# Second attention of the next four batches interleaved with the dense experts of the current four

## The chip, the cores and the metric

The kernel runs on one core of one Trainium2 chip. The metric is the device time of one execution in microseconds (us), as the median of several runs. The engines are called by their names in the profile: PE (TensorE), PEld (its weight loads), DVE (VectorE), ACT (ScalarE), POOL (GpSimd) and SP (SyncE, which here only issues DMAs).

## The reference

For 32 batches of 128 tokens with 128 features, and a context of 120 rows each, two layers are applied. Each layer adds a cross attention of the normalised input and then a mixture of experts of the normalised input:

```
x = x + attention0(layernorm(x), ctx)     # 16 heads
x = x + experts0(layernorm(x))            # 8 experts, the best 2 of each token, hidden size 512
x = x + attention1(layernorm(x), ctx)     # (z + softmax(q k) v) @ Wo.T + bo, one head
x = x + experts1(layernorm(x))            # below

# experts1, z = layernorm(x) as rows of tokens
aff = z @ centroids.T                                  # 64 experts
top = the 8 largest of aff + bias;  w = sigmoid(aff[top]), divided by their sum
out = silu(z @ Ws_up) @ Ws_down + sum over e of cw[:, e] * (silu(z @ W_up[e]) @ W_down[e])
```

The gates `cw` are zero outside the eight experts that a token chose. The kernel computes all 64 experts (hidden size 64 each) for every token and multiplies by the gates: this is what "dense experts" means below.

## The kernel before, in words

The program has six stages, each a block of its own that every engine leaves before the next begins: loads; `attention0` (up to about 400 us of the profile); `experts0` (about 423 to 634 us); `attention1` (634.6 to 849.7 us); `experts1` (849.7 to 1264.1 us).

**How work is ordered.** Nothing is scheduled automatically. Every engine has its own list of instructions and runs it strictly in order; semaphores join them. In the first four stages the helper `pipeline(eng, pieces, n, lead)` (L91) writes an engine's order: at step t each piece `(lag, work)` handles item t - lag, the first `lead` steps are written out and the rest is a loop of two steps per pass. A wait in a piece holds up every piece behind it on that engine.

**experts0** (L763). 40 tiles of 256 tokens, sorted by expert. Per tile PE does 24 matmuls of 256 columns (L852 to L854), two transposes (L838) and 24 matmuls of 128 columns (L871); ACT gelu (L901) and high parts (L893, L910); DVE products (L951), remainders (L941, L957) and the output with its bias (L965); POOL one remainder (L881). SP issues for every tile, in this order: rows (`load_rows`, L792), the up bias (`load_up_bias`, L798), the down bias (`load_out_bias`, L804) and the store of finished rows (`store_rows`, L809). Three of the four first read an address from a table. `load_up_bias` waits for the products of two tiles before, `store_rows` for the output; DVE at L965 waits for the store of two tiles before, as `yt` has two buffers.

**attention1** (L971). One batch at a time, in a software pipeline of nine steps. POOL gathers the two expert rows of every token (L1033, two indirect DMAs a batch); DVE combines them into `X` (L1076), takes statistics (L1084, L1092); POOL makes the reciprocal deviation (L1024, L1026); DVE normalises (L1100); PE turns (L1298) and projects q and k (L1303, L1304), ACT copies with bias (L1246, L1247); PE makes scores (L1310); DVE the maximum (L1107), ACT the exponential (L1254); PE turns the probabilities (L1316), attends (L1321), turns (L1327) and projects the output (L1332); DVE adds it to `X` (L1140). The second normalisation follows (L1146 to L1161, POOL L1024 and L1026 again), then the transpose (L1338), f16 high and low parts of the input of the experts (L1269, L1166), affinities (L1343), the choice of eight and the gates (L1182 to L1224, with a reciprocal of 64 elements at L1206), and their transpose into `CWT` (L1349, L1285). Most PE work here is f32: a matmul of 128 columns is a pair of instructions, a transpose a single one. In the same loop SP, ACT and DVE bring and split 1/32 of the weights of the dense experts per batch (L1015, L1274, L1172).

**experts1** (L1354). Eight groups of four batches (512 tokens). A group has 32 steps of two experts each and a step 33 for the shared expert. In step f PE spreads the gates (`psW`, L1404), computes the up projection as three f16 matmuls of 512 columns (L1413 to L1415) and the down projection of step f - LAG (L1423 to L1425, LAG = 3). ACT does silu (L1466) and the high part of the gated product (L1472); DVE the gated product (L1503) and its remainder (L1507). `psU` has three banks: `up(f)` waits for the silu of f - 3. The gates of step f wait for the product of f - 2. L1428 is the shared expert's down projection; the four transposes L1435 and the addition L1513 give the output, which SP stores. Group 0 is written out, groups 1 to 7 are a loop.

## Time and profile before

| | us |
|---|---|
| median of 3 runs (lowest to highest) | 1266.52 (1263.28 to 1267.07) |
| the profiled execution: its own time | 1266.1 |
| its span, first to last instruction | 1264.1 |
| PE busy, share of the span | 1018.7 (81%) |
| DVE busy | 989.4 (78%) |
| ACT busy | 751.6 (59%) |
| POOL busy | 400.8 (32%) |
| mean granted PE clock | 0.836 of full |

The profiled execution lasts 2.0 us longer than its span. How to read the views: a page of the profile gives busy time per engine and per group of instructions; the view of windows gives it for chosen stretches, with the granted PE clock as a share of 2.4 GHz (1.00 is 2.4 GHz, 0.50 is 1.2 GHz); the timeline lists single instructions with start and duration; the chain that ended last follows the end of the kernel back through what released each instruction. Matmuls overlap in the pipeline, so their durations are longer than the distance between their starts.

### The profile page before, as it was taken

The numbers are of one execution on the slowest core, as the hardware profiler recorded it, in microseconds if no ns is written. First come the engines' busy times: TensorE is split into PE (matmuls) and PEld (weight loads), VectorE is DVE, ScalarE is ACT, GpSimd is POOL, SyncE is SP. The second block draws the span as 40 slices with busy tenths as digits, with TensorE's granted clock in tenths as the row PEclk, the third lists the DMA queues.
The fourth block names the chain that finished last, engine by engine and source line by source line (L and its number), as shares of the span: only waits on it lengthen the run. The fifth ranks groups of instructions, "written<-read, shape, count | busy, mean of one in ns | idle before, by whom it ended". The sixth has DMA issues, their size and how long they took to land. (4 is left out here: it accounts for less than half of the span.)

```text
span 1264.1 us, 33727 instructions
## 1 busy us (share of the span) xinstructions
PE 1018.7 (81%) x8280; PEld 641.3 (51%) x8281; DVE 989.4 (78%) x3267; ACT 751.6 (59%) x1829; POOL 400.8 (32%) x629
## 2 busy tenths in 40 slices
PE   3887777787761489888747776769999999999998
PEld 1555555555541377777635555544444444444443
DVE  3799888888876466666659999988788888888886
ACT  2777666666663365566434444337777777777775
POOL 3456556555533122222277666620000000000000
PEclk9988778778865699999965555559999999999999
DMA  5111111111000222222221111100000000000000
GB/s 156 35 31 40 38 34 32 33 37 37 13 14 15 66 56 64 72 64 67 69 92 47 38 41 42 39 9 1 9 1 8 0 8 8 0 8 5 3 8 9
DMA packets 67797, 42.66 MB, mean 34 GB/s; under 512 B 12897, under 2 KB 65185, under 8 KB 67617
## 3 DMA queue, kind: packets, MB, share of 16 engines
q1 hardware_dynamic: 63648, 33.65, 9.6%
q0 software_dynamic: 4096, 8.40, 2.3%
q8 instruction: 23, 0.38, 0.1%
q14 instruction: 30, 0.24, 0.1%
HBM read 29.40 MB, written 12.62 MB: 33 GB/s over the span
## 5 line engine op out<-in xcount | busy, mean ns | idle before, releaser
L1503 DVE TENSOR_TENSOR hid<-psum,act_out 128x512 f32<-128x512 f32 x256 | 176.9, 691 | 69.3 <-ACT act_out L1466 69.3
L1466 ACT ACTIVATE act_out<-psum 128x512 f32<-128x512 f32 x256 | 152.8, 597 | 109.1 <-PE psum L1415 103.2
L1507 DVE TENSOR_TENSOR hid_lo<-hid,hid_hi 128x512 f16<-128x512 f32 x256 | 174.3, 681 | 5.1 <-ACT hid_hi L1472 5.1
L1472 ACT ACTIVATE hid_hi<-hid 128x512 f16<-128x512 f32 x256 | 159.0, 621 | 0.0
L852 PE MATMUL psum<-x_hi,w 128*128 128x256 f16 x320 | 88.6, 277 | 21.0 <-issue 19.7
L881 POOL TENSOR_TENSOR hid_lo<-hid,hid_hi 128x512 f16<-128x512 f32 x40 | 46.3, 1159 | 167.0 <-ACT hid_hi L910 167.0
L1404 PE MATMUL psum<-CWT,sel 128*128 (+1 forms) x256 | 97.6, 381 | 1.2 <-PEq L976 0.6
L1423 PE MATMUL psum<-hid_hi,W_hi 128*128 128x512 f16 x256 | 97.1, 379 | 0.5 <-DVE hid_lo L1507 0.5
L1413 PE MATMUL psum<-XT_hi,W_hi 128*128 (+1 forms) x256 | 97.5, 381 | 0.0
L1414 PE MATMUL psum<-XT_hi,W_lo 128*128 (+1 forms) x256 | 97.5, 381 | 0.0
L1415 PE MATMUL psum<-XT_lo,W_hi 128*128 (+1 forms) x256 | 97.5, 381 | 0.0
L1424 PE MATMUL psum<-hid_hi,W_lo 128*128 128x512 f16 x256 | 97.0, 379 | 0.0
L1425 PE MATMUL psum<-hid_lo,W_hi 128*128 128x512 f16 x256 | 97.0, 379 | 0.0
L605 ACT ACTIVATE e<-psum 120x512 f32<-120x512 f32 x128 | 75.1, 589 | 25.3 <-PE psum L712 24.9
L853 PE MATMUL psum<-x_hi,w 128*128 128x256 f16 x320 | 88.6, 277 | 0.0
L854 PE MATMUL psum<-x_lo,w 128*128 128x256 f16 x320 | 88.3, 276 | 0.0
L951 DVE SCALAR_TENSOR_TENSOR hid<-psum,b_up,y 128x256 f32<-128x256 f32 x160 | 74.2, 477 | 13.6 <-ACT y L901 11.8
L910 ACT ACTIVATE hid_hi<-hid 128x512 f16<-128x512 f32 x80 | 50.2, 627 | 57.7 <-PE psum L871 36.4
L375 DVE TENSOR_REDUCE mx<-psum 128x4 f32<-128x480 f32 x128 | 77.6, 647 | 7.3 <-PE psum L697 7.0
L901 ACT ACTIVATE y<-psum,b_up 128x256 f32<-128x256 f32 x160 | 72.3, 465 | 17.5 <-PE psum L854 17.5
L301 POOL DMA_INDIRECT xs<-sent,slot x64 | 66.0, 1031 | 44.5 <-DVE slot L485 30.2
L1033 POOL DMA_INDIRECT got<-ys,idx x64 | 66.8, 1044 | 39.2 <-DVE idx L1064 20.1
(244 smaller groups left out, 2637.6 us busy)
## 6 DMA issues: line engine op xcount, KB each, us to landing
xt<-xs SPq DMA_DIRECT2D x40, 128.0 KB, 2.2
ys<-yt SPq DMA_DIRECT2D x40, 128.0 KB, 2.7
w<-in_w_up SPq DMA_DIRECT2D x32, 128.0 KB, 2.1
stage<-in_w SPq DMA_DIRECT2D x32, 128.0 KB, 2.1
b_out<-in_b_down SPq DMA_DIRECT2D x40, 64.0 KB, 2.8
X<-in_x SPq DMA_DIRECT2D x4, 512.0 KB, 7.1
w<-in_w_down SPq DMA_DIRECT2D x32, 64.0 KB, 1.9
out_x<-res SPq DMA_DIRECT2D x8, 256.0 KB, 2.2
```

Source lines behind the costliest of these rows:

```text
L852: T.matmul(to, hi, x_hi[:, p, :], start=True, stop=False)
L1404: T.matmul(psW[f % 2][:, :], g.sel[:, P * f:P * f + P], weight, start=True, stop=True)
L1413: T.matmul(psU[f % 3][0:rows, :], hi, x_hi, start=True, stop=False)
L1414: T.matmul(psU[f % 3][0:rows, :], lo, x_hi, start=False, stop=False)
L1415: T.matmul(psU[f % 3][0:rows, :], hi, x_lo, start=False, stop=True).then_inc(up_done, 1)
L1423: T.matmul(psO[:, :], g.W1_hi[:, at:at + P], hid_hi[:, f % 4, :], start=f == 0, stop=False)
L1424: T.matmul(psO[:, :], g.W1_lo[:, at:at + P], hid_hi[:, f % 4, :], start=False, stop=False)
L1425: T.matmul(psO[:, :], g.W1_hi[:, at:at + P], hid_lo[:, f % 4, :], start=False, stop=False).then_inc(down_done, 1)
L1466: nc.scalar.activation(to, psU[f % 3][0:rows, :], ACT.Silu, scale=1 / (X_SCALE * W_SCALE)).then_inc(silu_ready, 1)
L1472: nc.scalar.activation(hid_hi[:, f % 4, :], hid[:, f % 4, :], ACT.Copy).then_inc(high_ready, 1)
L1503: V.tensor_tensor(hid[:, f % 4, :], psW[f % 2][:, :], act_out[:, f % 2, :], ALU.mult).then_inc(hid_ready, 1)
L1507: V.tensor_tensor(hid_lo[:, f % 4, :], hid[:, f % 4, :], hid_hi[:, f % 4, :], ALU.subtract).then_inc(low_ready, 1)
```

## The change

1. `attention1` and `experts1` become one stage, `layer1`, written out without loops. Its attention handles four batches per instruction where it can (512 columns), otherwise four instructions in a row. For i from -1 to 7 and f from 0 to 32 every engine does, in this order: step f of the dense experts of group i (if i is at least 0), its pieces of the attention of group i + 1 ("attention": from the transposed probabilities to `CWT`), and its pieces for group i + 2 ("prepare": combination, first normalisation, q and k, scores, exponential). POOL gathers for group i + 3. Before the loop group 0 is prepared by itself; the pass i = -1 has no experts.
2. The gates of step f are spread in step f + 1, after the up projection of f + 1. LAG goes from 3 to 7, the buffers of the product from 4 to 8. The remainders (`low`) go to POOL in three of four steps, and stay on DVE in the fourth.
3. Loading and splitting the weights of the dense experts moves into `experts0`, in 40 parts of 208 columns instead of 32 parts of 256: a fifth piece of every step of SP, and one more of ACT and of DVE. The copy of the gather's indices, the mask of the choice and a separate low part of the gates are gone; the factor 2048 moves from the low gates into the combination weights.
4. PSUM: the output sum's transposes share the two banks of the gates; the attention has two banks of its own, and ACT uses two functions with different tables (silu, exponential) in turn: `aff_exp` at f = 19 and `exponential` at f = 28.

The core of the diff (8 columns of indentation are cut; the bodies of the attention's pieces do what the lines named above do):

```diff
-W_PART = 2 * NFT * P // NB
...
+W_PART = 208
...
+stage = sb("stage", [P, 2, W_PART])
+weights_in, w_high, w_split = [sem("weights_in_even"), sem("weights_in_odd")], sem("w_high"), sem("w_split")
...
+    def load_weights(h, p):
+        j = 2 * h + p
+        wait_free(sp, w_split, j, 2)
+        sp.dma_start(stage[:, p, :], g.d_w1[:, ds(W_PART * j, W_PART)]).then_inc(weights_in[p], 16)
+    pipeline(sp, [(0, load_rows), (1, load_up_bias), (5, load_out_bias), (7, store_rows), (5, load_weights)], NT, 8)
...
+    def weights_high(h, p):
+        j = 2 * h + p
+        act.wait_ge(weights_in[p], 16 * h + 16)
+        A.activation(g.W1_hi[:, ds(W_PART * j, W_PART)], stage[:, p, :], ACT.Copy, scale=W_SCALE).then_inc(w_high, 1)
+    pipeline(act, [(1, gelu(0)), (2, high(1)), (1, gelu(1)), (0, x_copy), (1, gelu(2)), (1, high(0)), (1, gelu(3)), (4, weights_high)], NT, 4)
...
+    def weights_low(h, p):
+        j = 2 * h + p
+        dve.wait_ge(w_high, j + 1)
+        V.scalar_tensor_tensor(g.W1_lo[:, ds(W_PART * j, W_PART)], stage[:, p, :], W_SCALE, g.W1_hi[:, ds(W_PART * j, W_PART)],
+                               ALU.mult, ALU.subtract).then_inc(w_split, 1)
...
+                   (4, down_bias), (4, weights_low)], NT, 6)
...
+def layer1(nc, g):
...
+LAG = 7
+BUF = 8
...
+psW, psU, psO, psA, psB = g.bank[0:2], g.bank[2:5], g.bank[5], g.bank[6], g.bank[7]
+psA16 = psA.bitcast(F16)
...
+def gate_slot(i, f):
+    return f if i == 0 else NFT + NS * (i - 1) + f
+
+def sum_slot(i):
+    return gate_slot(i + 1, NFT) if i + 1 < NG else gate_slot(i, NFT) + 1
+
+def low_count(i, f):
+    per = (NFT // 4) * (1 if f % 4 == 0 else 3)
+    return i * per + (f // 4 if f % 4 == 0 else 3 * (f // 4) + f % 4 - 1) + 1
+
+def wait_low(eng, i, f):
+    eng.wait_ge(low_dve_ready if f % 4 == 0 else low_pool_ready, low_count(i, f))
...
+    def gather(n, k):
+        j, c = k // 2, k % 2
+        if n > 0 and k == 0:
+            pool.wait_ge(combined, 8 * n)
+        G.indirect_dma_start(got[:, j, c, :], None, g.ys[:, :],
+                             bass.IndirectOffsetOnAxis(g.slots[:, LOTS * n + j, c:c + 1], 0)).then_inc(gathered[j], 16)
...
+    def low(i, f):
+        if f % 4:
+            pool.wait_ge(high_ready, i * NFT + f + 1)
+            G.tensor_tensor(hid_lo[:, f % BUF, :], hid[:, f % BUF, :], hid_hi[:, f % BUF, :], ALU.subtract).then_inc(low_pool_ready, 1)
+
+    for n in range(2):
+        for k in range(8):
+            gather(n, k)
+        if n == 0:
+            x2_scale(0)
+            add_bo(0)
+    for i in range(-1, NG):
+        for f in range(NS):
+            if i >= 0 and f >= 2:
+                low(i, f - 2)
+            elif i > 0 and f == 0:
+                low(i - 1, NFT - 1)
+            if i + 1 < NG and f == 10:
+                x3_scale(i + 1)
+            if i + 2 < NG and f == 12:
+                x2_scale(i + 2)
+            if i + 2 < NG and f == 17:
+                add_bo(i + 2)
+            if i + 3 < NG and f >= 18 and f % 2 == 0:
+                gather(i + 3, (f - 18) // 2)
...
+    def multiply(i, f):
+        dve.wait_ge(silu_ready, i * NS + f + 1)
+        dve.wait_ge(gate_done, i * NFT + f + 1)
+        h = i * NFT + f - BUF
+        if h >= 0:
+            wait_low(dve, h // NFT, h % NFT)
+        V.tensor_tensor(hid[:, f % BUF, :], psW[gate_slot(i, f) % 2][:, :], act_out[:, f % 4, :], ALU.mult).then_inc(gate_used, 1)
...
+    def attention(n, f):
+        if f == 0:
+            p_copy(n)
+        if f == 1:
+            sum_inverse(n)
+        if f == 2 or f == 3:
+            attended(n, 2 * f - 4)
+            attended(n, 2 * f - 3)
+        if f == 7:
+            residual(n)
+        if f == 8:
+            for j in range(LOTS):
+                x3_statistics(n, j)
+        if f == 9:
+            for j in range(LOTS):
+                x3_variance(n, j)
+        if f == 12 or f == 13:
+            x3_norm(n, 2 * f - 24)
+            x3_norm(n, 2 * f - 23)
+        if f == 17:
+            biases(n)
+            x_low(n)
+        if f == 18:
+            for j in range(LOTS):
+                find_top(n, j)
+        if f == 19:
+            for j in range(LOTS):
+                replace_top(n, j)
+        if f == 20:
+            sigmoid(n)
+        if f == 22:
+            selected(n)
+        if f == 23:
+            weights(n)
+        if f == 24:
+            weight_parts(n)
+
+    def prepare(n, f):
+        if f == 1 or f == 5:
+            combine0(n, f // 2)
+            combine0(n, f // 2 + 1)
+        if f == 4 or f == 6:
+            combine1(n, f - 4)
+            combine1(n, f - 3)
+        if f == 10:
+            for j in range(LOTS):
+                x2_statistics(n, j)
+        if f == 11:
+            for j in range(LOTS):
+                x2_variance(n, j)
+        if f == 14 or f == 15:
+            x2_norm(n, 2 * f - 28)
+            x2_norm(n, 2 * f - 27)
+        if f == 26:
+            maximum(n)
...
+    for i in range(-1, NG):
+        for f in range(NS):
+            if i >= 0:
+                if f < NFT:
+                    multiply(i, f)
+                elif i > 0:
+                    add_x(i - 1)
+                if f >= 2:
+                    low(i, f - 2)
+            if i + 1 < NG:
+                attention(i + 1, f)
+            if i + 2 < NG:
+                prepare(i + 2, f)
+    add_x(NG - 1)
...
+    def silu(i, f):
+        act.wait_ge(up_done, i * NS + f + 1)
+        if f < NFT:
+            if i * NFT + f >= 4:
+                before = i * NFT + f - 4
+                act.wait_ge(gate_used, gate_slot(before // NFT, before % NFT) + 1)
...
+    def attention(n, f):
+        if f == 5:
+            r_copy(n)
+        if f == 15:
+            xn3_copy(n)
+        if f == 16:
+            x_high(n)
+        if f == 19:
+            aff_exp(n)
+        if f == 27:
+            cw_copy(n)
+
+    def prepare(n, f):
+        if f == 18:
+            xn2_copy(n)
+        if f == 21:
+            k_bias(n)
+        if f == 22:
+            q_bias(n)
+        if f == 28:
+            for j in range(LOTS):
+                exponential(n, j)
...
+    for i in range(-1, NG):
+        for f in range(NS):
+            if i >= 0:
+                silu(i, f)
+                if f >= 2:
+                    high(i, f - 2)
+                elif f == 0 and i > 0:
+                    high(i - 1, NFT - 1)
+                if f == LAG - 1 and i > 0:
+                    copy_sum(i - 1)
+            if i + 1 < NG:
+                attention(i + 1, f)
+            if i + 2 < NG:
+                prepare(i + 2, f)
+    high(NG - 1, NFT - 1)
+    copy_sum(NG - 1)
...
+    def gate(i, f):
+        slot = gate_slot(i, f)
+        if f == 0:
+            if i == 0:
+                pe.wait_ge(sel_in, 16)
+            pe.wait_ge(cwT_ready, i + 1)
+        if slot >= 2:
+            pe.wait_ge(gate_used, slot - 1)
+        T.matmul(psW[slot % 2][:, :], g.sel[:, P * f:P * f + P], flat(lots(g.CWT, i)), start=True, stop=True).then_inc(gate_done, 1)
...
+    def attention(n, f):
+        if f == 0:
+            turn_p(n)
+        if f == 2:
+            attend(n)
+        if f == 5:
+            turn_r(n)
+        if f == 7:
+            out_project(n)
+        if f == 15:
+            turn_xn3(n)
+        if f == 17:
+            affinities(n)
+        if f == 27:
+            turn_parts(n)
+
+    def prepare(n, f):
+        if f == 18:
+            turn_xn2(n)
+        if f == 20:
+            project_k(n)
+        if f == 22:
+            project_q(n)
+        if f == 25:
+            scores(n)
...
+    for i in range(-1, NG):
         for f in range(NS):
-            up(i, f)
-            if f >= LAG:
-                down(i, f - LAG)
-            elif not first(i):
-                down(i - 1, NS - LAG + f)
-            if f == TURN and not first(i):
-                turn_sum(i - 1)
-    group(0)
-    with pe.Fori(1, NG) as i:
-        group(i)
+            if i >= 0:
+                up(i, f)
+                if f >= 1:
+                    gate(i, f - 1)
+                elif i > 1:
+                    turn_sum(i - 2)
+                if f >= LAG:
+                    down(i, f - LAG)
+                elif i > 0:
+                    down(i - 1, NS - LAG + f)
+            if i + 1 < NG:
+                attention(i + 1, f)
+            if i + 2 < NG:
+                prepare(i + 2, f)
+    turn_sum(NG - 2)
     for f in range(NS - LAG, NS):
...
+    g.W1_hi, g.W1_lo = sb2("W1_hi", [P, NT * W_PART], F16), sb2("W1_lo", [P, NT * W_PART], F16)
...
-    attention1(nc, g)
-    experts1(nc, g)
+    layer1(nc, g)
```

## Rows read from the trace of the kernel before

**Rows 1.** Windows by stage: first experts' loop, second attention, dense experts.

```profile
core 0: us, PE busy (x) PEld busy (x) DVE busy (x) ACT busy (x) POOL busy (x), PEclk, DMA share, GB/s
423.00:620.00 197.00, 171.84 (x1917) 147.25 (x1918) 118.99 (x270) 118.24 (x275) 44.03 (x38) 0.97 0.23 62
634.60:849.70 215.10, 148.05 (x544) 108.84 (x544) 190.81 (x1022) 85.90 (x353) 135.91 (x224) 0.52 0.16 44
849.70:1264.10 414.40, 408.86 (x1864) 182.15 (x1864) 334.59 (x522) 295.76 (x530) 0.00 (x0) 0.99 0.02 5
```

**Rows 2.** The chain that ended last: the same matmul, one group apart.

```profile
954.97 1.05 PE psum L1428 x2
...
1005.78 1.05 PE psum L1428 x2
```

**Rows 3.** Groups of instructions, dense experts, 900 to 1250 us.

```profile
L1503 DVE TENSOR_TENSOR hid<-psum,act_out 128x512 f32<-128x512 f32 x221 | 152.7, 691 | 58.1 <-ACT act_out L1466 58.1
L1507 DVE TENSOR_TENSOR hid_lo<-hid,hid_hi 128x512 f16<-128x512 f32 x221 | 150.5, 681 | 4.4 <-ACT hid_hi L1472 4.4
L1472 ACT ACTIVATE hid_hi<-hid 128x512 f16<-128x512 f32 x221 | 137.3, 621 | 0.0
L1466 ACT ACTIVATE act_out<-psum 128x512 f32<-128x512 f32 x221 | 131.9, 597 | 94.8 <-PE psum L1415 89.0 <-DVE hid L1503 5.8
```

**Rows 4.** Timeline and source of the gathers L1033: start, duration; time to landing.

```profile
635.04 0.98 POOL L1033 DMA_INDIRECT got<-ys,idx  x1 [8.09 <-DVE idx L1064]
636.33 0.95 POOL L1033 DMA_INDIRECT got<-ys,idx  x1 [0.30 <-issue]
...
DMA to landing us min/median/max: 2.5/2.7/4.9
```

**Rows 5.** Timeline of PE at the lower clock: the same pairs.

```profile
652.51 0.73 PE L1303 MATMUL psum<-xn2T,w_small 128*128 128x128 f32 x2
653.03 0.62 PE L1304 MATMUL psum<-ctxT,w_small 128*128 128x120 f32 x2
```

**Rows 6.** Timeline of PE at the upper clock: four f32 transposes; f32 pairs.

```profile
656.60 0.39 PE L1303 MATMUL psum<-xn2T,w_small 128*128 128x128 f32 x2
656.82 0.38 PE L1304 MATMUL psum<-ctxT,w_small 128*128 128x120 f32 x2
...
1011.31 0.60 PE L1435 MATMUL psum<-consts,sumT 128*128 128x128 f32 x4
```

**Rows 7.** Timeline of ACT where the second attention loads its table.

```profile
645.39 0.35 ACT L1247 ACTIVATE k1T<-psum,cols 128x120 f32<-128x120 f32 x1
645.76 1.28 ACT L1254 ACT_TABLE_LOAD   x1
647.25 0.36 ACT L1254 ACTIVATE p<-psum,mx 128x120 f32<-128x120 f32 x1 [0.21 <-DVE mx L1113]
```

**Rows 8.** Source L1349: the last transpose of each batch in the second attention.

```profile
L1349 PE MATMUL psum<-ident,parts x32: 286/314/314, 668.7 to 848.9; 128*128 128x128 f16 x32
```

**Rows 9.** Source L881: GpSimd's remainder in the first experts.

```profile
L881 POOL TENSOR_TENSOR hid_lo<-hid,hid_hi x40: 1153/1159/1164, 435.5 to 625.8; 128x512 f16<-128x512 f32 x40
```

**Rows 10.** Timeline of SP, first experts: issues of two tiles at its shortest.

```profile
500.00 0.41 SPq L809 DMA_DIRECT2D ys<-yt  x1
...
503.82 0.35 SPq L804 DMA_DIRECT2D b_out<-in_b_down  x1
504.36 0.41 SPq L809 DMA_DIRECT2D ys<-yt  x1
...
509.46 0.41 SPq L809 DMA_DIRECT2D ys<-yt  x1
```

**Rows 11.** Timeline of SP: row loads thirty tiles apart.

```profile
461.93 0.39 SPq L792 DMA_DIRECT2D xt<-xs  x1
...
609.80 0.38 SPq L792 DMA_DIRECT2D xt<-xs  x1
```

**Rows 12.** Windows: first experts' steady loop (columns as in rows 1).

```profile
440.00:620.00 180.00, 159.48 (x1834) 137.51 (x1832) 111.64 (x254) 109.07 (x255) 41.72 (x36) 1.00 0.24 64
```

783 lines of the change are left out of this document (350 added, 433 removed).

## The prediction

> **What bounds the kernel now.** I read the windows by stage first, then the chain that ended last, the groups of instructions of the last stage, and the timelines where a stage starts or waits. The windows [rows 1] show two stages of opposite kind behind the first experts. The second attention takes 215.1 us: VectorE is busy for 190.8 of them, TensorE for 148.1, and that at a granted clock of 0.52. The dense experts take 414.4 us: TensorE is busy for 408.9 at 0.99, ScalarE for 295.8, VectorE for 334.6, GpSimd never. The chain goes through TensorE's matmuls there, and the same matmul returns after 1005.78 - 954.97 = 50.81 us, one group of four batches [rows 2]. So in the one stage TensorE waits at half clock for the others, in the other the others wait for it (58.1 and 94.8 us of 350 idle before L1503 and L1466) [rows 3]. The change is worth what of the 215.1 us fits beside the 414.4.
>
> **What goes: 215.1 us** of the second attention, with its split of weights.
>
> **Term 1, the way to the first dense matmul.** Group 0 has no cover: it is prepared alone, and the pass i = -1 runs its attention with group 1's preparation. The chain, engine by engine:
> - GpSimd: 8 gathers at 636.33 - 635.04 = 1.29 us, the last landing 2.7 us after its issue [rows 4]: 7 x 1.29 + 2.7 = 11.7. Two deviations of some 1.0: 2.0.
> - TensorE at the lower clock, as now: 16 pairs at 653.03 - 652.51 = 0.52 us [rows 5]: 8.3; four blocks of four f32 transposes at twice 0.60 [rows 6], less overlap, and four f16: 5.8; q and k (512 and 480 columns, twice 1.05 [rows 2]): 4.1. Sum 18.2.
> - VectorE: 190.8 / 32 = 6.0 us a batch [rows 1], 23.9 for four. Less the weight split, index copies and masks, the fixed cost of narrow instructions that are now one wide one, and x_low, which is beside the chain: I estimate 18.6.
> - ScalarE: four copies of 512 columns at 0.60 [rows 3], the exponentials of two groups at 1.9 (four times 0.36 [rows 7] and the read of the sum, overlapping), one table load of 1.28 [rows 7]: 7.5.
> - 25 handovers at 0.1: 2.5.
>
> That is 60.5, I take 61 us. Bounds: one batch alone now needs 668.7 - 635.0 = 33.7 us from first gather to last transpose [rows 4, 8], and the same steps must be gone through: 50 is the lower end. 75 if group 1's gathers and statistics, on the same queues, are not hidden.
>
> **Term 2, TensorE's own work: 414.4 us stay** (same matmuls; spreading the gates later and LAG 7 change their order only). Added at the upper clock: transposes 0.60 for four [rows 6]; a pair of 128 columns 656.82 - 656.60 = 0.22 in the densest place, I take 0.27; 512 columns f32 1.05. One attention is 3 x 0.60 + 12 x 0.27 + 0.4 = 5.4 us, one preparation 0.60 + 2 x 1.05 + 4 x 0.27 = 3.8. Behind the prologue there are 7 and 6 of them: 38 + 23 = 61 us. Bounds 50 (pairs at 0.22, no gaps) and 75 (an extra 0.15 us wherever f32 and f16 work change places).
>
> **Can the others keep up?** A group now lasts 50.8 + 9.2 = 60 us on TensorE. VectorE: 32 x 0.69 + 8 x 0.68 + 19 + 0.7 = 47. ScalarE: 32 x (0.60 + 0.62) + 2 x 0.60 + 6.5 (six wide copies, the exponentials) + 4 table loads of 1.28 = 52. GpSimd: 24 x 1.16 [rows 9] + 8 x 1.29 + 3 = 41. All below 60, so TensorE stays the bound, but bursts count. The largest: at f = 28 ScalarE loads a table, does four exponentials and loads the other back, 1.28 + 1.9 + 1.28 = 4.5 us. `up` of step f waits for silu of f - 3, a gate for the product three steps back, so TensorE can go on for about two steps and a half, 4 us. It waits 0.6 us there and, with the smaller burst at f = 19 and VectorE's reciprocal of 256 elements at f = 20 (L1206), perhaps 1.4 us a group: **Term 3, 10 us** (0 to 35). The attention's own handovers in TensorE's queue: I followed every piece, counting that VectorE's step f runs in TensorE's step f + 1. The tightest are turn_r (f = 5) and turn_xn3 (f = 15), which find their input about 0.4 us early. Behind a waiting transpose the next dense step is queued.
>
> The trace puts 1.49 us between the start of the table load and that of the exponential behind it, 0.21 of it a wait for VectorE [rows 7]; the sum goes by that. The Trainium skill (ScalarE: Activation LUTs, What ACT_TABLE_LOAD costs) says that every switch of tables costs some 2.66 us, because a drain belongs to it. By it each burst would be 2.8 us longer and term 3 about 35 instead of 10; the trace does not agree, as no drain is in the 1.49 us.
>
> **Term 4, the weights on SP's queue in the first experts.** Here a cost is hidden in a stage that looks unchanged. SP issues four DMAs a tile. At its shortest it needs 509.46 - 500.00 = 9.46 us for two tiles [rows 10], with hardly a wait in them; the stage takes (609.80 - 461.93) / 30 = 4.93 us a tile, 9.86 for two [rows 11]. So SP has 0.2 us a tile to spare, though no row calls it busy. The fifth piece has a wait, a computed address and an issue, as the store has, which comes 504.36 - 503.82 = 0.54 us after its neighbour, in the other parity 0.65. With 0.6 us a tile SP needs 10.66 us for two: SP becomes the bound and the stage grows by 0.8 us for each of the loop's 16 passes, 12.8 us. Rows, biases and the store for which `yt` waits all come later with it. Bounds: 0, if the piece runs in SP's waits after all, and 20, if the later stores add to VectorE's wait for them. ScalarE and VectorE get some 0.37 us more a tile each (208 columns of L1274 and L1172); they are busy 109 and 112 of 180 us, TensorE 159 [rows 12], so that is hidden. GpSimd's queue is not touched there. The old stage's weight loads on SP cost nothing and are no gain.
>
> **Sum.** Span 1264.1 - 215.1 + 61 + 61 + 10 + 12.8 = 1193.8, and 2.0 us around it: 1196 us against the profiled execution's 1266.1, 5.5% less. The median, 1266.5, is 0.4 us above that execution, so 1196 holds for it too. A difference of 0.3%, 4 us, is about what a measurement can tell from none.
>
> **Rivals.**
> - *Bursts or late handovers stall TensorE in every group.* If turn_r, turn_xn3 and the two table excursions each cost 1 us more, that is 4 us in seven groups, 28 us: 1224. For it: the margins of 0.4 us, and GpSimd now reads SBUF beside VectorE for 41 of 60 us. Against: the engines' sums. The Trainium skill (SBUF — State Buffer, SBUF: two separate sides) says that GpSimd and a VectorE instruction with two SBUF inputs lock each other out for a whole instruction; that would be such a cost, and no row here shows its size. Chance 0.20.
> - *The weights cost nothing in the first experts*, SP's piece fits its waits, and the rest is as forecast: 1196 - 13 = 1183. For it: 0.2 us of slack measured, and an issue of only 0.35. Chance 0.15.
> - *The prologue or the f32 blocks are at their upper bounds*: 1196 + 14 + 14 = 1224. Chance 0.10.
> - *The other side: TensorE's clock falls in the mixed stage.* Place: the waits in the last third of each group, behind the exponentials. In the first experts the clock stays at 1.00 with TensorE busy 159 of 180 us, in the second attention it is 0.52 at 148 of 215 [rows 1, 12]. A group's last third at 1.2 GHz costs 20 us more, 140 in seven: 1336. [...] Chance 0.04.
> - *The interleaving does not interleave*: some wait in TensorE's queue ties each group to its whole attention chain, 49 us after the gathers. Seven such groups would eat all: near 1500. The distances in f speak against it. Chance 0.01.
>
> **How the numbers follow.** The forecast has 0.50, by its own terms 1181 to 1211. Below lies the second rival (1183), and terms 1 and 2 at their low ends (1174); above the first and third, 1224. The range 1176 to 1226 leaves out the last two rivals and the worst of the first. Faster takes 0.95 from all but the last two; slower their 0.05 less what little falls near no change: faster 0.95, same 0.01, slower 0.04.
>
> **What the changed profile would show.** First `up` matmul (old L1413) some 61 us after the first gather, with the clock at 0.5 in between; from there TensorE busy 97% or more at 1.00; the shared expert's L1428 some 60 us apart in groups 0 to 5, 51 in the last. Four table loads a group of 1.28 us, with TensorE idle about 1 us in step 31 or 32. In the first experts xt to xt 5.3 us instead of 4.93, with SP's issues evenly spaced and no waits between them. Wrong would be: 4.93 there; a prologue over 75; groups over 64 us apart; a clock below 0.95 behind the prologue.

## The result and the profile after

The changed kernel takes 1167.57 us (median of 4 runs, 1166.14 to 1169.49) against 1266.8 us of the kernel before beside it. The ratio is 0.922, with a 95% interval from 0.920 to 0.924. The forecast was 1196 us with a range from 1176 to 1226: the direction came and the size did not. The gain was 99 us where 70 were forecast, and the time lies below the range. The profiled execution has a span of 1164.0 us and took 1166.1 in all.

The windows of the changed kernel show the two stages that took 215.1 and 414.4 us [rows 1] as one. Ahead of 692 us stands the prologue; then one group of the mixed stage.

```profile
641.00:665.00 24.00, 5.85 (x16) 2.85 (x16) 5.12 (x23) 3.49 (x5) 15.06 (x16) 0.55 0.26 80
665.00:692.00 27.00, 15.34 (x56) 10.47 (x57) 16.67 (x65) 5.38 (x15) 13.19 (x14) 0.56 0.08 22
...
821.05:880.30 59.25, 58.24 (x290) 29.22 (x290) 47.91 (x105) 47.10 (x87) 42.07 (x38) 1.00 0.05 14
```

The columns are start and end, length, busy time of PE, PEld, DVE, ACT and POOL with their instructions in brackets, granted PE clock, DMA share and GB/s. Two things are to be seen. In the prologue TensorE still runs at a granted clock of 0.55 and is busy for 5.85 of 24 and then 15.34 of 27 us; the busiest engine is GpSimd in the first window (15.06) and VectorE in the second (16.67). And in a group of the mixed stage TensorE is busy for 58.24 of 59.25 us at the upper clock, while the other engines have taken in the whole attention and are still at 71 to 81%.

Three marks divide the span: the first gather, the first dense matmul, and the end. From the timelines of POOL and PE:

```profile
641.86 0.98 POOL L1085 DMA_INDIRECT got<-ys,slots  x1 [8.37 <-POOLq L765]
...
692.02 0.38 PE L1592 MATMUL psum<-XT_hi,W_hi 128*128 128x512 f16 x1
```

| | before | forecast | after |
|---|---|---|---|
| first gather | 635.04 [rows 4] | 647.8 | 641.86 |
| from there to the first dense matmul | (215.1, the stage) | 61 | 50.2 |
| from there to the end of the span | 414.4 | 414.4 + 71 | 472.0 |
| span | 1264.1 | 1193.8 | 1164.0 |

So 5.9 us of the miss lie in the first experts, 10.8 in the prologue and 13.4 in the mixed stage (the parts of the forecast add up to 0.4 more than its span, as the first gather comes 0.4 us into the old stage). The marks are not equally good. In the changed kernels below whose first experts are alike the first gather comes at 638.5 to 644.2 us, and where the prologue is alike it takes 50.2 to 52.2 us, of which this run has the shortest; the stretch behind the first dense matmul, where it is alike and behind the same prologue, takes 471.9 to 472.1 us.

TensorE's timeline gives the price of a block. Columns: start, duration, line, operands, number of instructions.

```profile
823.34 0.38 PE L1614 MATMUL psum<-hid_lo,W_hi 128*128 128x512 f16 x1
823.55 1.05 PE L1558 MATMUL psum<-w_small,rT 128*128 128x128 f32 x8
824.44 0.38 PE L1592 MATMUL psum<-XT_hi,W_hi 128*128 128x512 f16 x1
...
868.65 0.38 PE L1594 MATMUL psum<-XT_lo,W_hi 128*128 128x512 f16 x1
868.87 0.60 PE L1624 MATMUL psum<-consts,sumT 128*128 128x128 f32 x4
869.30 0.38 PE L1612 MATMUL psum<-hid_hi,W_hi 128*128 128x512 f16 x1
```

Dense matmuls start 0.216 us apart though each lasts 0.38. The four f32 matmuls (eight instructions) of the output projection last 1.05, but they move the dense matmul behind them only by 824.44 - 823.34 - 0.216 = 0.88 us; four f32 transposes last 0.60 and cost 869.30 - 868.65 - 0.216 = 0.43. Done for every block of this group: transposes of p, r, xn2 0.43 each, of xn3 0.49; the four narrow f32 blocks 0.83 to 0.89; k 0.81, q 0.86; the f16 transposes 0.38. That is 4.3 us for an attention and 3.0 for a preparation.

The only idle stretch of TensorE in a group stands before the shared expert's up projection, and ScalarE shows why:

```profile
865.19 0.38 PE L1614 MATMUL psum<-hid_lo,W_hi 128*128 128x512 f16 x1
866.58 0.40 PE L1592 MATMUL psum<-XT_hi,ws_hi 128*64 128x512 f16 x1 [1.01 <-ACT act_out L1442]
```

```profile
860.72 0.59 ACT L1442 ACTIVATE act_out<-psum 128x512 f32<-128x512 f32 x1
861.19 0.63 ACT L1449 ACTIVATE hid_hi<-hid 128x512 f16<-128x512 f32 x1
861.84 1.28 ACT L1402 ACT_TABLE_LOAD   x1
863.14 0.36 ACT L1402 ACTIVATE p<-psum,mx 128x120 f32<-128x120 f32 x1
...
864.63 1.28 ACT L1442 ACT_TABLE_LOAD   x1
865.93 0.60 ACT L1442 ACTIVATE act_out<-psum 128x512 f32<-128x512 f32 x1
```

Between the silus of steps 28 and 29 stand a copy, two table loads and the exponentials, 5.2 us from start to start. The banks of `psU` let TensorE run three steps ahead, then it waits. The place is the one that the forecast gave. By distance the stretch costs 866.58 - 865.19 - 0.216 = 1.17 us, where the sum had 0.6.

In the first experts SP's own timeline is now full:

```profile
502.84 0.38 SPq L794 DMA_DIRECT2D xt<-xs  x1
504.15 0.33 SPq L800 DMA_DIRECT2D b_up<-b_col  x1
505.40 0.33 SPq L806 DMA_DIRECT2D b_out<-in_b_down  x1
505.94 0.41 SPq L811 DMA_DIRECT2D ys<-yt  x1
506.52 0.34 SPq L816 DMA_DIRECT2D stage<-in_w  x1
508.08 0.39 SPq L794 DMA_DIRECT2D xt<-xs  x1
```

Nearly the same distances return in every pass, 10.33 us for two tiles (mean of the stretch from 460 to 610 us) where it was 9.86 [rows 11]. What SP waits for in that stretch (us in total, times, longest), in the kernel before and in the changed one:

```profile
SPq L797 <- DVE hid L951: 6.3, 10, 1.0
```

```profile
SPq L799 <- DVE hid L963: 0.3, 2, 0.2
```

So SP had 6.3 us to spare in 150, and has none now.

### The profile page after: what moved, and what is told of

It is laid out like the page before. It is cut to its first block and busy times, and to the rows that moved or that the text cites. A ratio compares the mean times of both kernels' runs of the same rounds, so it can differ in the third digit from the quotient of the medians.

```text
span 1164.0 us, 29006 instructions
## 1 busy us (share of the span) xinstructions
PE 939.7 (81%) x8184; PEld 590.6 (51%) x8185; DVE 859.4 (74%) x2603; ACT 754.7 (65%) x1671; POOL 599.4 (51%) x701
## 5 line engine op out<-in xcount | busy, mean ns | idle before, releaser
L1111 POOL TENSOR_TENSOR hid_lo<-hid,hid_hi 128x512 f16<-128x512 f32 x192 | 238.3, 1245 | 146.6 <-ACT hid_hi L1449 143.5
L1273 DVE TENSOR_TENSOR hid<-psum,act_out 128x512 f32<-128x512 f32 x256 | 173.7, 685 | 104.4 <-ACT act_out L1442 36.9
L1449 ACT ACTIVATE hid_hi<-hid 128x512 f16<-128x512 f32 x256 | 159.9, 625 | 16.6 <-DVE hid L1273 15.8
L888 POOL TENSOR_TENSOR hid_lo<-hid,hid_hi 128x512 f16<-128x512 f32 x40 | 46.3, 1158 | 173.0 <-ACT hid_hi L917 173.0
L1604 PE MATMUL psum<-CWT,sel 128*128 128x512 f16 x256 | 97.2, 380 | 1.8 <-DVE hid L1273 1.8
L1592 PE MATMUL psum<-XT_hi,W_hi 128*128 128x512 f16 x256 | 97.1, 379 | 0.0
L1594 PE MATMUL psum<-XT_lo,W_hi 128*128 128x512 f16 x256 | 97.0, 379 | 0.0
L1593 PE MATMUL psum<-XT_hi,W_lo 128*128 128x512 f16 x256 | 97.0, 379 | 0.0
L258 POOL TENSOR_SCALAR ve<-mv 128x1 f32<-128x1 f32 (+1 forms) x96 | 22.8, 237 | 130.6 <-DVE mv L351 91.0
L301 POOL DMA_INDIRECT xs<-sent,slot x64 | 66.0, 1031 | 44.5 <-DVE slot L485 30.3
L1085 POOL DMA_INDIRECT got<-ys,slots x64 | 66.4, 1037 | 21.2 <-issue 10.2
```

Of the source, the lines that this page charges most:

```text
L1111: G.tensor_tensor(hid_lo[:, f % BUF, :], hid[:, f % BUF, :], hid_hi[:, f % BUF, :], ALU.subtract).then_inc(low_pool_ready, 1)
L1273: V.tensor_tensor(hid[:, f % BUF, :], psW[gate_slot(i, f) % 2][:, :], act_out[:, f % 4, :], ALU.mult).then_inc(gate_used, 1)
L1449: A.activation(hid_hi[:, f % BUF, :], hid[:, f % BUF, :], ACT.Copy).then_inc(high_ready, 1)
L1592: T.matmul(psU[f % 3][0:rows, :], hi, x_hi, start=True, stop=False)
L1593: T.matmul(psU[f % 3][0:rows, :], lo, x_hi, start=False, stop=False)
L1594: T.matmul(psU[f % 3][0:rows, :], hi, x_lo, start=False, stop=True).then_inc(up_done, 1)
```

## The experiments

All kernels were compared with the kernel before, which took 1264.1 to 1264.8 us beside them, so a ratio is the number to compare: the changed kernel has 0.922 (0.920 to 0.924). Of a profile I give its marks too. A single first gather is good to some 3 us only (the scatter above); the distance of two tiles is good to 0.03.

**1. The weights' load on GpSimd's queue.**

```diff
-pipeline(sp, [(0, load_rows), (1, load_up_bias), (5, load_out_bias), (7, store_rows), (5, load_weights)], NT, 8)
+pipeline(sp, [(0, load_rows), (1, load_up_bias), (5, load_out_bias), (7, store_rows)], NT, 8)
...
-pipeline(pool, [(0, low)], NT, 2)
+pipeline(pool, [(0, low), (1, load_weights)], NT, 4)
```

> The changed kernel, but the weights' load of each tile in the first experts is issued from GpSimd's queue, not SP's. Theory (SP's queue is the bound of that stage in the changed kernel, two tiles 10.33 us against 9.86 before): the pair of tiles goes back to 9.8 to 9.9 us, the stage loses 16 to 20 times 0.47 us, and the whole is 7 to 9 us below the changed kernel's 1167.6, some 1160. Rival (the wider stage comes from ScalarE's and VectorE's two added pieces or from the DMA traffic, SP's row is only full because it waits for its turn): two tiles stay at 10.3 us and the time at 1166 to 1169.

Ratio 0.920 (0.919 to 0.921), two tiles 10.03 us, first gather at 638.83. Neither theory holds whole: SP's piece costs 0.30 of the 0.47 us, and the rest stays. SP waits again for VectorE's products, 8.6 us in the same 150, so it is no longer the bound. The total is 1164.3 where 1160 was expected, and its interval overlaps that of the changed kernel.

**2. Part 3 of the change alone, on the kernel before.** `experts0` is that of the changed kernel; in `attention1` the pieces `weights_high` and `weights_low` leave the lists of ACT and DVE, and SP's list goes:

```diff
-pipeline(sp, [(0, load_weights)], NB, 2)
```

> The kernel before with part 3 of the change alone: loading and splitting the dense experts' weights in the first experts, 40 parts of 208 columns; the second attention no longer does it. Theory: the first experts take 7 us more (10.33 instead of 9.86 us for two tiles) as in the changed kernel, and the second attention, where VectorE was busy 190.8 of 215.1 us, gives back what a 256-column remainder costs on VectorE, about 0.35 us a batch, 0 to 11 us. Total between 1263 and 1274. Rival (the extra DMA piece only costs in the company of the rest of the change): the first experts stay at 9.86 and the total is 1255 to 1266.

Ratio 1.004 (1.002 to 1.005), 5.2 us slower. The first gather comes 8.5 us later than in the kernel before (643.50), and the second attention gives back some 3. So this part alone is a loss, as the theory says; it is the price of having the weights ready when the mixed stage starts.

**3. The high part of step 26 behind the exponentials.**

```diff
 silu(i, f)
-if f >= 2:
+if f == 28 and i + 2 < NG:
+    pass
+elif f >= 2:
     high(i, f - 2)
...
     prepare(i + 2, f)
+if i >= 0 and f == 28 and i + 2 < NG:
+    high(i, f - 2)
```

> The changed kernel, but in step 28 ScalarE does its four exponentials, with the two table loads, before the high part of step 26 and not behind it. Nothing else moves. Theory (TensorE's only idle stretch of a group, 1.01 us before the shared expert's up matmul, ends with the silu of step 29, which is late by what ScalarE does between the silus of 28 and 29): the stretch shrinks by one copy at its pitch of 0.5 us, or 0.65 us with its tail, in six groups: 3 to 4 us less, 1164. Rival (the stretch is set by the maximum on VectorE, and the exponentials only start when it is done): no change, 1167 to 1168.

Ratio 0.921 (0.920 to 0.922), and TensorE's stretch is still 1.0 us, six times. The expectation was wrongly worked out, not the theory: the copy was moved from before the exponentials to behind them, and still stood between the two silus. The order within the excursion does not count, its sum does. Experiment 9 takes the copy out of it.

**4. No change of tables.** Both exponentials of the second layer (L1402, L1425) became silus; the softmax and the sigmoid of the gates are thereby not computed.

```diff
-A.activation(flat(en[:, :, :]), psB[:, 0:LOTS * E1], ACT.Exp, scale=-1.0).then_inc(en_ready, 1)
+A.activation(flat(en[:, :, :]), psB[:, 0:LOTS * E1], ACT.Silu, scale=-1.0).then_inc(en_ready, 1)
```

> The changed kernel with silu in place of both exponentials of the second layer's attention (softmax and the gates' sigmoid), so ScalarE never changes its table there. This changes what these two compute, but neither shapes nor order. Theory (four table loads of 1.28 us a group cost only the 1.0 us of TensorE's idle stretch in step 31 or 32): 6 to 8 us less than 1167.6 in the groups and 1 to 5 us in the prologue, where table loads stand on the chain: 1155 to 1161. Rival (a switch costs more than its load, and TensorE loses time at the smaller excursion in step 19 as well): 14 us or more less, below 1154. Rival (the other lengths hide even the 1.0 us): 1166 to 1168.

Ratio 0.915 (0.913 to 0.917), 1158.66 us. Behind the prologue the waits of TensorE that are left in it are these (what it waited for, us in total, times, longest), first of the changed kernel, then without the loads:

```profile
PE psum L1592 <- ACT act_out L1442: 5.9, 6, 1.0
PE psum L1604 <- DVE hid L1273: 1.8, 2, 1.5
PE psum L1552 <- DVE r L1195: 1.4, 1, 1.4
PE psum L1624 <- ACT sumT L1455: 0.7, 1, 0.7
```

```profile
PE psum L1552 <- DVE r L1195: 1.4, 1, 1.4
PE psum L1624 <- ACT sumT L1455: 0.7, 1, 0.7
```

The part from the first dense matmul to the end is 1156.5 - 694.1 = 462.4 us instead of 472.0: the table loads cost 9.6 us in the mixed stage. A group is 58.01 us instead of 59.25, and the one group that has an attention but no preparation beside it 54.97 instead of 57.29. The prologue did not become shorter (52.0 us). Nothing points to a cost of a load beyond its length.

**5. Each narrow f32 matmul of the attention twice**, in the output projection as here, and likewise in scores, attend and affinities.

```diff
 for j in range(LOTS):
+    T.matmul(psB[:, P * j:P * j + P], rT[:, P * j:P * j + P], wo1, start=True, stop=True)
     last = T.matmul(psB[:, P * j:P * j + P], rT[:, P * j:P * j + P], wo1, start=True, stop=True)
```

> The changed kernel with each of the attention's narrow f32 matmuls (scores, attend, output projection, affinities) issued twice in a row, the second over the first with the same result. Behind the prologue these are 108 matmuls more. Theory (TensorE sets the pace, and a block of four costs the 0.88 us by which it moves the dense matmuls around it, not its durations): 27 blocks by 0.88 = 24 us more there, and 16 to 20 matmuls at the lower clock, 8 to 10 us, in the prologue: 1199 to 1203 against the changed kernel's 1167.6. Rival (durations are the price, 0.27 for one as forecast): 29 us and more behind the prologue, 1205 to 1208. Rival (TensorE is not the bound and the work goes into waits): less than 15 us behind the prologue.

Ratio 0.943 (0.939 to 0.946), 1191.1 us, about 26 us more. From the first dense matmul to the end it is 1189.9 - 697.4 = 492.5, 20.5 more; the prologue 7.2 more. A group grows from 59.25 to 62.17 us. That is less than four blocks at 0.88 = 3.5, and the wait before the shared expert shows where 0.5 us went: it fell from 1.0 to 0.5, as TensorE now comes later to it. So TensorE sets the pace, a block's price is its distance, and the forecast's 0.27 a matmul (29 us) is refuted. The whole lies below the 1199 to 1203 that were expected, as the wait took 3 us of the 24 and the prologue grew by less than 8.

**6. The same pieces without the interleaving.**

```diff
-for i in range(-1, NG):
+for i, experts in [(i, False) for i in range(-1, NG - 1)] + [(i, True) for i in range(NG)]:
     for f in range(NS):
-        if i >= 0:
+        if experts:
...
-        if i + 1 < NG:
+        if not experts and i + 1 < NG:
             attention(i + 1, f)
```

> The changed kernel with its pieces as they are (four batches per instruction, LAG 7, weights early), but not interleaved: first the passes with attention and preparation alone for all eight groups, then the dense experts of all groups. Theory (the gain comes from the cover of the dense experts alone; uncovered, a pass takes the 27 us that the prologue's pass takes): 25 + 7 times 27 + 24 = 238 us for the attention, then 414: about 1290 to 1305, slower than before (1265). Rival (the wide instructions make the attention itself cheap, 15 us a group): 1175 to 1195, near the changed kernel.

Ratio 1.028 (1.025 to 1.031), 1300.6 us. The four-batch instructions by themselves do not make the attention cheap. Uncovered, eight groups in a row are dearer than the old pipeline of single batches; that this is because the old pipeline had nine batches under way at a time was not tried. All of the gain, and 36 us more, is the cover.

**7. GpSimd's remainder of 16 columns.** Three of four low parts are left at zero in the other columns.

```diff
-G.tensor_tensor(hid_lo[:, f % BUF, :], hid[:, f % BUF, :], hid_hi[:, f % BUF, :], ALU.subtract)
+G.tensor_tensor(hid_lo[:, f % BUF, 0:16], hid[:, f % BUF, 0:16], hid_hi[:, f % BUF, 0:16], ALU.subtract)
```

> The changed kernel with GpSimd's remainder of the gated product cut from 512 columns to 16, so the low part of three in four products is left at zero in the other columns, which changes the output a little. All waits stay. Theory (VectorE's stretched instructions, 1.26 us for the sum before the reciprocal instead of 0.29 in the prologue, 1.17 instead of 0.29 for the cast, are held up by GpSimd's reads of SBUF, and TensorE is the bound anyway): these rows fall to 0.3 to 0.5 us, VectorE's busy time of a group from 47.9 to about 43, and the time stays within 3 us of 1167.6. Rival (the contention stands on the chain of a group): 5 us or more less. Rival (the stretch has another source, e.g. ScalarE): rows unchanged.

Ratio 0.918 (0.915 to 0.920), 1161.4 us, some 5 us less by the ratios; from the first dense matmul to the end it is 1162.4 - 695.9 = 466.5 us, 5.5 less. Groups of one pass in the mixed stage, first of the changed kernel, then of this one (operation, shapes and count, then busy us and mean ns of one):

```profile
L1166 DVE TENSOR_SCALAR xn<-X,mv,rstd 128x128 f32<-128x128 f32 x4 | 2.4, 650 | 0.0
...
L1247 DVE SCALAR_TENSOR_TENSOR ws<-rest,sig 128x256 f32<-128x256 f32 x1 | 1.4, 1379 | 0.0
L1240 DVE TENSOR_SCALAR sig<-en 128x256 f32<-128x256 f32 x1 | 1.3, 1259 | 0.0
...
L1263 DVE CAST parts<-cw 128x256 f16<-128x256 f32 x1 | 1.2, 1170 | 0.0
```

```profile
L1170 DVE TENSOR_SCALAR xn<-X,mv,rstd 128x128 f32<-128x128 f32 x4 | 1.2, 344 | 0.0
...
L1251 DVE SCALAR_TENSOR_TENSOR ws<-rest,sig 128x256 f32<-128x256 f32 x1 | 0.4, 418 | 0.0
...
L1244 DVE TENSOR_SCALAR sig<-en 128x256 f32<-128x256 f32 x1 | 0.3, 319 | 0.0
L1267 DVE CAST parts<-cw 128x256 f16<-128x256 f32 x1 | 0.3, 281 | 0.0
```

VectorE's busy time of a group falls from 47.91 to 42.37 us, and the group from 59.25 to 58.53. The stretch is GpSimd's doing; of 5.5 us of VectorE's in a group, 0.7 reach TensorE, in the stretch before the shared expert (0.5 instead of 1.0 us). The rows fell as the theory had it, but the time fell by more than its 3 us: the first rival, that a part of the contention stands on the chain, holds in kind.

**8. Idle matmuls in the prologue.**

```diff
+def warm(k):
+    for _ in range(k):
+        T.matmul(psO[:, :], g.W1_hi[:, 0:P], g.W1_hi[:, 0:N], start=True, stop=True)
...
+warm(80)
 turn_xn2(0)
+warm(2)
...
+fill = {0: 10, 2: 3, 5: 5, 7: 2, 15: 19, 17: 2, 20: 2, 25: 3}
...
+if i == -1:
+    warm(fill.get(f, 0))
```

> The changed kernel with idle f16 matmuls of 512 columns on TensorE wherever it waits in the prologue (80 before the first transposes, then 2 to 19 before a piece), their result overwritten later. Theory (TensorE's share of the chain from the first gather to the first dense matmul is 21.3 us at the lower clock, and half of it at the upper): granted clock 1.00 in 645 to 692, the blocks of four f32 matmuls at 0.9 to 1.1 us instead of 2.08, the way to the first dense matmul 40 to 43 us instead of 50.1, the total 1157 to 1161. Rival (the added matmuls stand in front of the pieces and cost what the clock gives): 1165 to 1170. Rival (the clock does not rise by them): rows unchanged and 1168 or more.

Ratio 0.919 (0.917 to 0.921), 1162.0 us. The windows read 0.95 and 0.94 instead of 0.55 and 0.56 for the clock:

```profile
641.00:665.00 24.00, 23.55 (x104) 10.78 (x102) 5.74 (x24) 4.60 (x12) 15.68 (x17) 0.95 0.20 59
665.00:692.00 27.00, 21.55 (x108) 11.61 (x107) 17.36 (x66) 8.84 (x23) 12.03 (x14) 0.94 0.09 23
```

The way to the first dense matmul is 686.06 - 638.46 = 47.6 us instead of 50.2. It would be nearly 4 us less, but 80 matmuls were too many: the first transposes began 19.3 us after the first gather and not 15.5. And 1 us is lost again behind it: TensorE waits 1.4 us for group 1's exponentials there, and the next dense matmuls last 0.63 us instead of 0.38, so that the part to the end is 472.9 us. This profile's total is 5 us below that of the changed kernel, but 3.4 of them are its earlier first gather, which the edit does not touch. The theory's 40 to 43 us are missed for a second reason as well, which the chain of the prologue shows. Columns: start, length, what; pauses of 0.02 us are left out.

```profile
677.65 1.12 PE psum L1574 x8
...
678.79 0.42 DVE biased L1225
679.22 0.61 DVE XT_lo L1221
679.83 0.51 DVE top L1230 x4
680.33 0.78 DVE rest L1236 x4
681.11 0.21 DVE sig L1240
...
681.35 1.76 DVE sig L1242
...
683.14 0.43 DVE ws L1247
```

With TensorE faster, the choice of experts on VectorE comes onto the chain, and TensorE waits 2.08 us for it. In the changed kernel it lies beside TensorE's preparation of group 1, and ends just as that does.

**9. The high part of step 26 behind the silu of step 29.**

```diff
 silu(i, f)
+if f == 29 and i + 2 < NG:
+    high(i, f - 3)
-if f >= 2:
+if f >= 2 and not (f == 28 and i + 2 < NG):
     high(i, f - 2)
```

> The changed kernel, but in step 28 ScalarE leaves the high part of step 26 out and does it behind the silu of step 29. Unlike in the run that only moved it behind the exponentials, the copy no longer stands between the silus of 28 and 29. Theory (what stands between these two silus sets TensorE's idle stretch of 1.01 us; a copy's pitch is 0.5 to 0.65 us): the stretch falls to 0.4 to 0.5 us and a group to 58.6 to 58.8 instead of 59.25, six times: 3 to 4 us less, 1162. Rival (the remainder of step 26, now later, stalls the down projection or the product): no gain, 1165 to 1168.

The stretch fell to 0.5 us (2.7 us in six), the groups from 59.25 to 58.80, as expected. The first group is longer (59.61 us instead of 58.82), and the mixed stage gains 1.5 us, not 3 to 4. The ratio of 0.921 (0.919 to 0.923) cannot tell the 2.7 us from none.

**10. All remainders on VectorE** (first line pair GpSimd's `low`, second VectorE's).

```diff
-if f % 4:
+if False:
...
-if f % 4 == 0:
+if True:
```

> The changed kernel with every remainder of the gated product on VectorE, as before the change; GpSimd keeps gathers and deviations. Theory (VectorE had 47.9 us of work in a group of 59.25, less some 4 us of stretch by GpSimd's reads; 24 remainders of 0.68 us more make 60 and its bursts no longer fit): groups of 61 to 64 us with VectorE at 95% or more, TensorE waiting for it, 1180 to 1205. Rival (without the contention VectorE still keeps up): groups at or below 59.3, 1160 to 1168.

Ratio 0.931 (0.929 to 0.932), 1177.6 us. A group is 60.50 us, VectorE busy for 55.88 of them (92%, not 95), TensorE waits 1.1 us for xn3 and up to 0.8 for the silu in each. So handing three remainders of four to GpSimd is worth 10 us in all, contention included. The time is below the 1180 to 1205 us expected: VectorE was not full, it was late with its bursts.

**11. The weights in one early DMA.** SP's list has no `load_weights`, and `weights_high` and `weights_low` have lag 6.

```diff
-stage = sb("stage", [P, 2, W_PART])
+stage = sb("stage", [P, NT * W_PART])
...
+nc.gpsimd.dma_start(stage[:, :], g.d_w1).then_inc(weights_in, 16)
 pipeline(pool, [(0, low)], NT, 2)
```

> The changed kernel, but the dense experts' weights come in one DMA from GpSimd's queue at the start of the first experts into a buffer of their full size; the split in 40 pieces stays, two steps later. Theory (the SP queue, not the split and not the bytes, is what lengthened two tiles from 9.86 to 10.33 us; with the piece issued by GpSimd they took 10.06, as GpSimd's issue of 0.56 us and the remainders on VectorE at 0.68 instead of 0.38 us beside it came in its place): two tiles at 9.85 to 9.95, the first gather 5 to 8 us earlier, total 1157 to 1161. Rival (the split on VectorE and ScalarE sets 10.06): two tiles at 10.05 or more, 1162 to 1167. The first tiles may be late by the big transfer in either case, up to 5 us.

Ratio 0.922 (0.921 to 0.924): nothing gained. Two tiles take 9.99 us, which is between the theory's 9.85 to 9.95 and the rival's 10.05, and the start pays for it. In the window from 423 to 460 us TensorE is busy for 22.68 us instead of 29.88, and the DMAs move 149 GB/s instead of 52.

**12. Three pieces together, first try.** The edits of experiments 11, 9 (in step 19 as well) and 8, the last with 60 idle matmuls at the start:

```diff
-warm(80)
+warm(60)
```

> The changed kernel with the weights in one early DMA, the late high part (in steps 28 and 19), and the idle matmuls in the prologue with 60 instead of 80 before the first transposes, as 80 made it start 3.9 us late. Theory (the three act on three stretches that follow one another): 5 to 7 us in the first experts, 9 to 10 us in the prologue (way to the first dense matmul 41 to 44 us), 4 to 6 us in the groups: 1144 to 1152. Rival (they share a bound, e.g. VectorE's choice of experts, which the faster prologue laid open, or later weights at the end of the first experts): 1152 to 1160.

Ratio 0.920 (0.919 to 0.922), 1165.2 us, beyond both the theory's and the rival's range. The prologue is 44.1 us, but the first gather comes at 643.98, and a group takes 59.5 us: TensorE waits 0.6 us for the gates' `parts` in five of them, a wait that the changed kernel does not have. I put that down to the copy held back in step 19; it was not tried alone.

**13. Three pieces together, second try.** The edits of experiments 1, 9 (step 28 only) and 8 with 60:

```diff
-pipeline(pool, [(0, low)], NT, 2)
+pipeline(pool, [(0, low), (1, load_weights)], NT, 4)
...
+warm(60)
```

> The changed kernel with the weights' load on GpSimd's queue, the late high part in step 28 only, and the idle matmuls in the prologue with 60 before the first transposes. Theory (the three stretches follow one another, and what went wrong in the other combination was the one big transfer at the start of the first experts, about 4 us, and the high part held back in step 19, which made the gates' parts late by 0.6 us a group): 3 us from the first experts, 6 us in the prologue (way to the first dense matmul 44 us), 2.5 us in the groups: 1153 to 1157. Rival (the gains overlap): 1158 to 1163.

1154.9 us, ratio 0.914 (0.912 to 0.915): the fastest kernel of the study, 0.9% below the changed one by the ratios. Two tiles take 9.99 us, the way to the first dense matmul 681.09 - 636.64 = 44.5, a group 58.8. The part behind the first dense matmul is 471.9 us all the same, no less than in the changed kernel: what the groups gain is lost behind the faster prologue, where dense matmuls last 0.63 us from 681.5 to 687.6 and the first group takes 59.6. So the 11 us of this profile's gain are 5.2 by the first gather and 5.7 in the prologue; the piece in the groups did not pay here.

**14. SP's fifth piece with a narrow split.** The split of the weights handles 8 of 208 columns, on ScalarE as here and on VectorE likewise, so the dense experts work on zeros but for these.

```diff
-A.activation(g.W1_hi[:, ds(W_PART * j, W_PART)], stage[:, p, :], ACT.Copy, scale=W_SCALE)
+A.activation(g.W1_hi[:, ds(W_PART * j, 8)], stage[:, p, 0:8], ACT.Copy, scale=W_SCALE)
```

> The changed kernel with SP's five pieces a tile, but the split of the weights cut from 208 to 8 columns a piece on ScalarE and VectorE, so the dense experts work on zeros but for these; their buffers are cleared first, which makes the first experts start up to 20 us late, and only the steady distance of two tiles is read. Theory (SP's queue alone sets the pace): 10.3 us for two tiles. Rival (the two added pieces set it together with SP): 9.9 to 10.1.

Two tiles take 10.38 us (10.3 in most passes), and SP waits 0.5 us between 470 and 630 us. With SP's piece and hardly a split the pace is that of the changed kernel, and with the split and no piece it is 9.99 to 10.03: SP's queue sets 10.33 alone, and a second bound lies just below it.

**15. The gates in their own step.**

```diff
-up(i, f)
-if f >= 1:
-    gate(i, f - 1)
-elif i > 1:
-    turn_sum(i - 2)
+if f < NFT:
+    gate(i, f)
+elif i > 0:
+    turn_sum(i - 1)
+up(i, f)
```

> The changed kernel with the gates of step f spread in step f again, ahead of the up projection, as before the change, and the sum's transposes one place earlier to keep the order of the two banks; LAG stays 7. Theory (a gate then waits for the product of two steps back, which VectorE, busy with bursts of the attention, delivers late; one step behind hides that): TensorE waits for VectorE's product in every burst, groups of 61 to 66 us, 1178 to 1210. Rival (LAG 7 and the three banks of the up projection are enough): within 2 us of the changed kernel, 1165 to 1169.

Ratio 0.952 (0.949 to 0.955), 1205.8 us. A group takes 65.1 to 65.8 us. The waits from 710 to 1150 us are of one kind:

```profile
PE psum L1604 <- DVE hid L1273: 34.9, 22, 3.0
```

**16. The down projection three steps behind.**

```diff
-LAG = 7
+LAG = 3
```

> The changed kernel with the down projection three steps behind the up projection instead of seven, eight buffers kept. Theory (the chain from up through silu, product, high part and remainder on GpSimd at 1.16 to 1.25 us takes about 4 us without bursts, 3 steps are 4.5 us and the excursion of 4 us in step 28 and VectorE's bursts do not fit): TensorE waits for the remainder or the high part behind each burst, groups of 62 to 67 us, 1185 to 1220. Rival (the bound is in the up projection's three banks anyway, and the lag hides nothing): 1165 to 1170.

Ratio 1.075 (1.073 to 1.078), 1360.1 us, beyond both theories: groups of 85.3 us, slower than before the change by 95 us in all. The waits from 710 to 1150 us:

```profile
PE psum L1612 <- DVE hid_lo L1278: 61.0, 42, 1.5
PE psum L1612 <- POOL hid_lo L1111: 55.2, 62, 3.5
```

That is 104 waits in 440 us, in which TensorE does some 170 steps. The gates, the high part and the remainder each come one step later than before the change, so three steps are too few even without a burst.

## Why the prediction missed

**The mechanism was right in the mixed stage.** TensorE sets its pace, the attention hides behind the dense experts (experiment 6: without the cover 1300.6 us), the clock stays at 1.00, table loads leave TensorE idle for 1.01 us before the shared expert. ScalarE, VectorE and GpSimd need 47.1, 47.9 and 42.1 us a group where 52, 47 and 41 were worked out. What missed are sizes of terms, all in one direction, and in term 1 also what stands on the path.

**Term 2 (61 us, measured 48), the largest miss: durations were used as costs.** Per block 0.60, 0.27 a matmul and 1.05 were priced; the profile after has 0.43, 0.22 and 0.81 to 0.86. 7 attentions at 4.3 and 6 preparations at 3.0 make 48 us, and experiment 4, where no table load disturbs, has 462.4 - 414.4 = 48.0, with 58.01 - 50.81 = 7.2 a group. The trace of before had the better number. The dense matmul behind the four transposes of [rows 6] starts 1011.74 - 1011.31 = 0.43 us after them:

```profile
1011.74 0.38 PE L1404 MATMUL psum<-CWT,sel 128*128 x1
```

The lower bound of 50 was still above the truth. With pairs at 0.22 and the other durations kept, its own terms give 55, so the 50 does not follow from what stands beside it.

**Term 1 (61 us, measured 50.2, and up to 52.2 with the same prologue): work of group 1 was priced onto the path, and busy times were taken for costs.** From the affinities of group 0 at 682.68 two paths run side by side. TensorE goes on with group 1's preparation up to the scores, and VectorE chooses the experts of group 0. They meet at the transposes of the gates at 691.78:

```profile
690.63 1.15 PE L1532 MATMUL psum<-k1T,q1T 128*128 128x120 f32 x8 [0.78 <-ACT q1T L1388]
691.78 0.40 PE L1577 MATMUL psum<-ident,parts 128*128 128x128 f16 x4
```

```profile
684.68 0.42 DVE L1225 TENSOR_TENSOR biased<-psum,rows 128x256 f32<-128x256 f32 x1 [2.52 <-PE psum L1570]
...
691.30 0.43 DVE L1265 TENSOR_TENSOR parts<-cw,parts 128x256 f16<-128x256 f32 x1
```

The choice ends at 691.73 and the scores at 691.78, so neither path alone was the longer one. The forecast had the choice in VectorE's share and no second pair of projections in TensorE's, which is VectorE's path. Along it the profile has: GpSimd and its DMA 13.9 us (forecast 13.7), TensorE 15.7 (18.2), ScalarE 4.0 (7.5), VectorE 15.2 (18.6), handovers some 1.4 (2.5). So no single engine failed. ScalarE was given the exponentials of two groups and a table load, of which only one group's exponentials, 1.5 us, are on the path; VectorE's share came from its busy time by batches in the old stage; TensorE's from durations. Experiment 8 bears this out: with TensorE faster, the rows of the choice are the chain.

**Term 3 (10 us, measured 9.6): the total held, its parts did not, and that is luck in part.** The sum had 1.4 us a group in seven groups, 0.6 of it at step 28's excursion. Experiment 4 gives 59.25 - 58.01 = 1.24 us in most groups, nearly all of it at that excursion (1.17 by distance), and 57.29 - 54.97 = 2.3 in the seventh, which has no such excursion; there TensorE waits for VectorE's product. No wait was found behind step 19 in the other groups. That the term stays small rests on parts of the change that the forecast did not price by what they hold off. The later gates and LAG 7 stood in it as a change of order only; with the gates in their own step the kernel is 38 us slower (experiment 15), and with LAG 3 some 193 (experiment 16). With all remainders on VectorE it is 10 us slower (experiment 10). The rival of stalls in every group is what experiments 10 and 15 show, and the change avoids it. The drain that the Trainium skill adds to a load (ScalarE: Activation LUTs, What ACT_TABLE_LOAD costs) does not show: two loads and four exponentials stand between 861.84 and 865.93, 4.1 us, and their own lengths fill it.

**Term 4 (12.8 us, measured 6.8 by the first gather, 16 times 0.47 = 7.5 by the pace of the loop's passes): right place, piece too dear.** SP's queue is the bound (its waits above, experiments 1 and 14). But five pieces a tile need 10.33 us for two where four needed 9.46 at their shortest, which is 0.43 us a piece and not 0.6. Why the pace without the piece is 9.99 to 10.03 and not 9.86 stays open; experiments 1 and 11 still have the split on VectorE and ScalarE, but no run took both away.

**The rival of contention.** The Trainium skill (SBUF — State Buffer, SBUF: two separate sides) says that whichever of a VectorE and a GpSimd instruction starts first keeps the port pair that they share for its whole length. Experiment 7 agrees in kind: rows of 0.28 to 0.42 us become 1.17 to 1.38 beside remainders of 1.25 us on GpSimd. The same section lets VectorE take part also with one SBUF input when it runs in a faster mode; the sum L1240 and the cast L1263 have one input and are stretched. The price was 0.7 us a group and 5.5 in all, a fifth of the 28 us of the rival. It was not in the sum as a term.

**The range.** Its lower end was 1176, above the 1174 that the prediction itself gives for terms 1 and 2 at their low ends, and the rival without term 4 (1183) was not added to them. Terms 1, 2 and 4 at their low ends together give 1196 - 11 - 11 - 12.8 = 1161, and the measured 1167.6 lies inside that. A rival had terms 1 and 2 both dearer, and none had them cheaper. Yet both were priced from durations and busy times, and such an error makes them too dear together.

## What to carry to other kernels

Price work that is added to a busy queue by the distance between the neighbours' starts, not by its duration, and look for the one place in the old trace where such a block stands among such neighbours. Take for a chain only what is on it, in order, and name for each piece what runs beside it; an engine's busy time divided by items is no chain. Where two paths meet, price both: here they ended 0.05 us apart, and a profile's chain shows only one. When work is laid under a bound engine, the distance between producer and consumer (gates one step behind, LAG 7), with the remainders on an idle engine, is what makes it fit: these are worth 38, 193 and 10 us here, the last with the 5.5 us of contention already taken off.
